# Half of one field's gathers replaced by a look-up in ten slices of its table, with a new order on TensorE

## The diff under test

Field 26 (12500 rows) moves to the front of the gathered fields. In tiles 3, 5, ... 15 it is not gathered: its table is loaded into SBUF as ten slices of 1250 rows, split there into three bf16 parts (TensorE subtracts, ScalarE copies), and looked up by 30 matmuls and one for the candidates; the one-hot matrices of the ten slices come from two ScalarE activations per such tile. In odd tiles VectorE, not TensorE, sums the third chunk of pairs. The maxima read their candidates with a stride (field, candidate, dimension instead of field, dimension, candidate), so the tables keep their own order. TensorE's and ScalarE's work has a new order inside a window.

```diff
+SLICES = VOCABS[SLICED] // (ROWS * SLOTS)
+SLICED_ROUND, SLICED_COL = 3, 320
+FIRST_SLICED = 3
+SLICE_ROUNDS = [(0, 3), (3, 3), (6, 3), (9, 1)]
...
-TURN_SUMS = 3
+TURN_SUMS = 2
...
# SyncE
+            rows_of_slices = tables[SLICED].rearrange("(s p c) d -> p s (c d)", p=ROWS, c=SLOTS)
+            sp.dma_start(table[0:EVEN, :, :], rows_of_slices[0:EVEN, :, :]).then_inc(table_loaded, 16)
+            sp.dma_start(table[EVEN:ROWS, :, :], rows_of_slices[EVEN:ROWS, :, :]).then_inc(table_loaded, 16)
...
# GpSimd
+                        if f == SLICED and t >= FIRST_SLICED and t % 2 == FIRST_SLICED % 2:
+                            continue
...
# VectorE
                 nc.vector.tensor_reduce(
-                    emb_at(t, SMALL_PLACE + first, n).rearrange("p a x -> p (a x)"),
-                    bank[:, from_bank, 0:width_of(r)].rearrange("p (x c) -> p x c", c=CANDS[first]),
+                    emb_at(t, SMALL_PLACE + first, n).rearrange("p a (f d) -> p (a f) d", d=D),
+                    bank[:, from_bank, 0:width_of(r)].rearrange("p (f c d) -> p f d c", c=CANDS[first], d=D),
                     AX.X, ALU.max).then_inc(picked, 1)
...
-                sum_pairs(t, place, SUM_AT, PAIR_AT[5])
+                sum_pairs(t, place, SUM_AT + (1 - place) * P, PAIR_AT[5])
...
# TensorE, in look_up
+                if apart and r == SLICED_ROUND:
+                    look = bank[:, to_bank, SLICED_COL:SLICED_COL + SLOTS * D]
+                    at = TEN_FIELDS.index(SLICED) * SLOTS * D
+                    nc.tensor.matmul(look, named_ten[0:ten_rows, bass.ts(t, P)],
+                                     far_ten[0:ten_rows, at:at + SLOTS * D], start=True, stop=False)
+                    for k in range(SLICES):
+                        for i in range(PARTS):
+                            mm = nc.tensor.matmul(look, sliced[:, k, :], slice_parts[:, i, k, :],
+                                                  start=False, stop=(k == SLICES - 1 and i == PARTS - 1))
...
# TensorE: one round of the split (4 rounds, in the windows of tiles 0 and 1)
+                nc.tensor.matmul(left, ident[0:ROWS, 0:ROWS], tab[:, slice_cols_of(r)], start=True, stop=False)
+                pe.wait_ge(slice_firsts, r + 1)
+                nc.tensor.matmul(left, minus_ident_bf[0:ROWS, 0:ROWS],
+                                 slice_parts[:, 0, first:first + n, :].rearrange("p s x -> p (s x)"),
+                                 start=False, stop=True).then_inc(slice_rests, 1)
...
# TensorE's window, without the parts for tiles 0 and 1
+                if place == 1:
+                    sum_chunk(t - 1, 1 - place, 2, GROUP1_STEP)
+                elif before > 1:
+                    layer2(t - 2)
                 if before > 0:
-                    sum_chunk(t - 1, 1 - place, 2, GROUP1_STEP)
                     turn_sums(t - 1, 1 - place, loads)
-                if before > 1:
-                    layer2(t - 2)
-                if before > 0:
-                    layer1(t - 1, 1 - place, 0)
-                if before > 1:
-                    layer3(t - 2)
-                if look:
-                    look_up_rounds(t + 1, 1 - place, (2, 3))
+                if look:
+                    look_up_rounds(t + 1, 1 - place, (2, 3), apart)
+                if before > 1:
+                    if place == 1:
+                        layer2(t - 2)
+                    else:
+                        layer3(t - 2)
                 sum_chunk(t, place, 0, SMALL_STEP)
                 if before > 0:
-                    layer1(t - 1, 1 - place, 1)
+                    if before > 1 and place == 1:
+                        layer3(t - 2)
+                    layer1(t - 1, 1 - place, 0)
...
# ScalarE, once per sliced tile
+                nc.scalar.activation(
+                    sliced[:].rearrange("p s (j n) -> p s j n", n=SUB),
+                    sids[0:ROWS, :].rearrange("p (j s n) -> p s j n", s=SLICES, n=SUB),
+                    ACT.Abs, bias=minus_row[0:ROWS, :]).then_inc(slices_apart, 1)
...
+                nc.scalar.activation(at, at, ACT.Relu, bias=one[0:ROWS, :], scale=-1.0).then_inc(slices_made, 1)
```

More of the change, by code:

```diff
@@ L23 @@
           1250, 125000, 1000, 1250, 1250, 1250, 1250, 1000, 1000, 1250, 12500, 125000, 12500, 125000, 125000, 125000]
[L26 to L30, removed]
+SLICED = 26
+LOOKED = [f for f in range(F) if VOCABS[f] == 1250] + [f for f in range(F) if VOCABS[f] == 1000]
+LARGE = [SLICED] + [f for f in range(F) if f not in LOOKED + [SLICED]]
+FIELDS = LOOKED + LARGE
+S = len(LOOKED)
+TENS = sum(VOCABS[f] == 1250 for f in LOOKED)
 EIGHTS = S - TENS
+SMALL = [SLICED] + LOOKED
+TEN_FIELDS = LOOKED[0:TENS] + [SLICED]
 ROWS = 125
-CANDS = [VOCABS[f] // ROWS for f in SMALL]
+CANDS = [VOCABS[f] // ROWS for f in LOOKED]
 CAND_AT = [sum(CANDS[:i]) for i in range(S + 1)]
@@ L125, in dlrm_tower @@
         parts = sb("parts", [ROWS, PARTS, N_CANDS * D], BF16)
-        ids_flat = sb("ids_flat", [P, S, SUB], I32)
-        groups_int = sb("groups_int", [P, S, SUB], I32)
+        slice_parts = sb("slice_parts", [ROWS, PARTS, SLICES, SLOTS * D], BF16)
+        ids_flat = sb("ids_flat", [P, len(SMALL), SUB], I32)
+        groups_int = sb("groups_int", [P, len(SMALL), SUB], I32)
         groups_f16 = sb("groups_f16", [P, S, SUB], F16)
+        slices_f16 = sb("slices_f16", [P, SLICES, SUB], F16)
+        sids = sb("sids", [P, SLICES * P], F16)
+        sliced = sb("sliced", [ROWS, SLICES, P], BF16)
         gids = sb("gids", [P, 2, S * P], F16)
@@ L139, in dlrm_tower @@
         cand_int = sb("cand_int", [P, SLOTS], I32)
[L140 to L145, removed]
+        field_int = sb("field_int", [P, len(TEN_FIELDS), SLOTS], I32)
+        place_int = sb("place_int", [P, len(TEN_FIELDS) * SLOTS], I32)
+        same_field = sb("same_field", [P, len(TEN_FIELDS) * SLOTS])
+        same_place = sb("same_place", [P, len(TEN_FIELDS) * SLOTS])
+        others = sb("others", [P, len(TEN_FIELDS) * SLOTS], BF16)
+        far_ten = sb("far_ten", [P, len(TEN_FIELDS) * D * SLOTS], BF16)
         far_eight = sb("far_eight", [P, EIGHTS * D * CANDS[TENS]], BF16)
@@ L207, in dlrm_tower @@
         onehot_made = sem("onehot_made")
+        table_loaded = sem("table_loaded")
+        slice_firsts = sem("slice_firsts")
+        slice_rests = sem("slice_rests")
+        slice_seconds = sem("slice_seconds")
+        slice_thirds = sem("slice_thirds")
+        slices_stored = sem("slices_stored")
+        sids_loaded = sem("sids_loaded")
+        slices_apart = sem("slices_apart")
+        slices_made = sem("slices_made")
         looked = sem("looked")
@@ L269, in sums_done, with slice_cols_of @@
             return SUMS * t + k + 1
+        def slice_cols_of(r):
+            first, n = SLICE_ROUNDS[r]
+            return slice(first * SLOTS * D, (first + n) * SLOTS * D)
         def rounds_done(t, r):
@@ L276, in stretches_done, with sliced_before, first_group_landed @@
             return len(STRETCHES) * (t - 1) + k + 1
+        def sliced_before(t):
+            return (t - FIRST_SLICED) // 2
+        def first_group_landed(place, lands):
+            if place == FIRST_SLICED % 2:
+                return (GROUPS[0] - 1) * lands + FIRST_SLICED // 2
+            return GROUPS[0] * lands
         block = ctx.enter_context(nc.Block())
@@ L282, in load_tables @@
             for i in range(first + skip, first + (count or n)):
-                rows = tables[SMALL[i]].rearrange("(p x) d -> p (x d)", x=CANDS[i])
+                rows = tables[LOOKED[i]].rearrange("(p x) d -> p (x d)", x=CANDS[i])
                 at = slice(CAND_AT[i] * D, CAND_AT[i + 1] * D)
@@ L317, in _ @@
             sp.dma_start(b2_sb[:], b2).then_inc(w_loaded, 16)
+            sp.wait_ge(tab_copied, 2 * len(ROUNDS))
+            rows_of_slices = tables[SLICED].rearrange("(s p c) d -> p s (c d)", p=ROWS, c=SLOTS)
+            table = tab[:, 0:SLICES * SLOTS * D].rearrange("p (s x) -> p s x", s=SLICES)
+            sp.dma_start(table[0:EVEN, :, :], rows_of_slices[0:EVEN, :, :]).then_inc(table_loaded, 16)
+            sp.dma_start(table[EVEN:ROWS, :, :], rows_of_slices[EVEN:ROWS, :, :]).then_inc(table_loaded, 16)
             sp.wait_ge(first_onehot, 1)
             load_gids(2)
+            sp.wait_ge(slices_stored, 16)
             for t in range(2, TILES):
@@ L324, in _ @@
                     load_gids(t + 1)
+                    if t + 1 >= FIRST_SLICED and t % 2 == 0:
+                        if t + 1 > FIRST_SLICED:
+                            sp.wait_ge(slices_apart, sliced_before(t + 1))
+                        load_sids(t + 1)
                 sp.wait_ge(summed, chunks_done(t - 2, CHUNKS - 1))
@@ L394, in _ @@
             dve.wait_ge(others_steps, 3)
-            for far, fields, n in ((far_ten, TENS, SLOTS), (far_eight, EIGHTS, CANDS[TENS])):
-                nc.vector.tensor_copy(far[:].rearrange("p (f d c) -> p f d c", d=D, c=n),
```

(135 more changed lines are left out.)

86 lines of the change are left out of this document (57 added, 29 removed).

## The computation

```python
e = jnp.stack([tbl_0[ids[:, 0]], ..., tbl_31[ids[:, 31]]], axis=1)       # (2048, 32, 16), float32
z = jnp.sum(e[:, row, :] * e[:, col, :], axis=2)                          # 496 pairs, row < col
h = jnp.concatenate([z, dense_ctx], axis=1)                               # (2048, 512)
h = jnp.maximum(h @ W_top1 + b_top1, 0.0)
h = jnp.maximum(h @ W_top2 + b_top2, 0.0)
y = h @ W_top3
```

## The kernel as it stood

| what | before |
|---|---|
| time, median of 3 runs | 316.15 us (315.53 to 316.4) |
| time of the profiled execution | 315.12 us |
| its span | 313.3 us |
| TensorE matmuls busy | 276.1 us (88%) |
| VectorE busy | 248.6 us (79%) |
| of that, VectorE's 96 maxima | 53.2 us |
| ScalarE busy | 146.1 us (47%) |
| GpSimd busy | 228.4 us (73%) |
| chain that ended last | GpSimd 71%, issue 23% |

### One profiled run, no edit

The page is one execution under the profiler, slowest core; times in us unless marked ns, Lnnn a source line. Parts: engine busy times, 40 slices in busy tenths (PEclk is TensorE's granted clock), DMA queues, the critical chain, the costliest instruction groups (busy, mean ns, idle before and its releaser), DMA issues.

```text
span 313.3 us, 7424 instructions
## 1 busy us (share of the span) xinstructions
PE 276.1 (88%) x2748; PEld 260.7 (83%) x2748; DVE 248.6 (79%) x326; ACT 146.1 (47%) x311; POOL 228.4 (73%) x250
## 2 busy tenths in 40 slices
PE   0685789999999999999997998979979797998796
PEld 0284789999999999999997987879879796997695
DVE  6679989988898898886876949768696776949563
ACT  2967284555545464635362644427254262313312
POOL 6777777777777777777777777777777777777750
PEclk9956699999999999999999999999999999999999
DMA  6693003020303030202030210303002000000000
GB/s 147 156 314 117 7 10 81 8 80 6 81 11 79 6 79 7 79 6 79 7 79 6 51 35 7 79 7 79 6 7 79 6 7 7 8 8 6 8 8 1
DMA packets 19036, 14.51 MB, mean 46 GB/s; under 512 B 9727, under 2 KB 16461, under 8 KB 19022
## 3 DMA queue, kind: packets, MB, share of 16 engines
q1 hardware_dynamic: 10284, 11.69, 12.0%
q0 software_dynamic: 7680, 1.98, 7.6%
q10 hardware_dynamic: 1058, 0.66, 0.7%
HBM read 14.24 MB, written 0.08 MB: 46 GB/s over the span
## 4 chain that ended last, share of the span: by engine, by line
POOL 71%; issue 23%; DVE 2%; DMA 1%; PE 1%; POOLq 0%; ACT 0%; ACTq 0%
POOL emb L363 71%; DVE prod L482 1%; DMA emb<-tbl,idx 1%; DVE z_last L510 1%; DMA idx<-ids 1%; PE bank L796 1%; POOLq L114 0%; PE bank L773 0%; PE bank L804 0%; DVE h2T L603 0%; PE bank L663 0%; DVE prod L491 0%; ACT zT L974 0%; ACT y L892 0%; ACT bank L868 0%
## 5 line engine op out<-in xcount | busy, mean ns | idle before, releaser
L363 POOL DMA_INDIRECT emb<-tbl,idx x240 | 227.2, 947 | 73.9 <-issue 72.9
L482 DVE TENSOR_TENSOR prod<-emb,bank 128x1904 f32<-128x1904 f32 (+5 forms) x51 | 94.4, 1853 | 39.1 <-DMA emb<-tbl,idx 39.1
L656 PE MATMUL bank<-ident,prod 128*128 128x128 f32 x768 | 97.1, 280 | 2.0 <-DVE prod L491 1.5
L656 PEld LDWEIGHTS bank<-ident,prod 128*128 128x128 f32 x768 | 90.9, 196 | 2.4 <-DVE prod L491 1.7
L638 PE MATMUL bank<-parts,onehot 125*128 125x160 bf16 (+1 forms) x816 | 81.2, 234 | 0.0
L638 PEld LDWEIGHTS bank<-parts,onehot 125*128 125x128 bf16 x816 | 65.8, 101 | 0.3
L676 PE MATMUL bank<-zT,w_sb 128*128 128x128 f32 x480 | 63.6, 276 | 1.5 <-ACT zT L875 1.5
L676 PEld LDWEIGHTS bank<-zT,w_sb 128*128 128x128 f32 x480 | 58.2, 192 | 2.0 <-ACT zT L875 2.0
L463 DVE TENSOR_REDUCE emb<-bank 128x480 f32 (+5 forms) x96 | 53.2, 585 | 5.8 <-PE bank L638 5.1
L635 PE MATMUL bank<-far_ten,named_ten 100*128 100x160 bf16 x160 | 39.6, 247 | 19.7 <-DVE emb L463 13.1
L473 DVE TENSOR_TENSOR prod<-bank,emb 128x2176 f32<-128x2176 f32 x16 | 38.7, 2419 | 4.1 <-ACT bank L861 4.0
(11 more groups left out here) (71 smaller groups left out, 132.0 us busy)
## 6 DMA issues: line engine op xcount, KB each, us to landing
gids<-small_ids_f SPq DMA_DIRECT2D x16, 544.0 KB
emb<-tbl,idx POOLq DMA_INDIRECT x240, 2.4
w_sb<-w SPq DMA_DIRECT2D x1, 1024.0 KB
w_sb<-w SPq DMA_DIRECT2D x1, 512.0 KB
tab<-tbl SPq DMA_DIRECT2D x7, 56.0 KB
tab<-tbl SPq DMA_DIRECT2D x5, 70.0 KB
tab<-tbl ACTq DMA_DIRECT2D x5, 70.0 KB
z_last<-dense SPq DMA_DIRECT2D x16, 8.0 KB, 1.6
```

The costliest lines, as they stand in the source:

```text
L363: nc.gpsimd.indirect_dma_start(emb[:, t, at:at + D], None, tables[f], bass.IndirectOffsetOnAxis(ap=idx[:, t, f:f + 1], axis=0)).then_inc(d ...
L482: return nc.vector.tensor_tensor(prod[:, at * D:(at + n * a) * D].rearrange("p (j i d) -> p j i d", j=n, d=D), strided(emb_at(t, PLACES[g] ...
L656: mm = nc.tensor.matmul(bank[:, Z_BANK + place, c * P:(c + 1) * P], v[:, d, :], ident[:], start=(d == 0), stop=(d == D - 1), is_transpose= ...
```

## On the chip

| what | before | after |
|---|---|---|
| time, median of 8 runs | 316.08 us (315.53 to 316.4) | 327.82 us (326.99 to 328.66) |
| span of the profiled execution | 313.3 us | 326.3 us |
| chain that ended last | GpSimd 71%, issue 23% | TensorE 57%, VectorE 15%, issue 13% |
| last gather starts | 302.2 us | 293.0 us |

The account below looks back on a forecast made before the run. GpSimd's issue of gathers was taken to bound the kernel: 316.15 us - 8.8 for seven gathers removed + 0.6 for leftover backlog = 308.0 us, range 306.3 to 313.5.

Parts of the forecast that it names:

- the gathers' 8.8 us: GpSimd's gather issue: seven gathers removed at 1.252 us each, 8.8 us off the path that sets the end.
- +1.5 us per pair of tiles: TensorE: at most 3.2 us of added matmuls, less 2.0 for 16 transposes gone, plus 0.3 for one turn.
- 31.7 us a pair: VectorE: 2 x 14.55 us plus 2.6 for 128 more pair sums and one more pick.
- The step from work to pace: TensorE: two tiles take 2 x 16.11 + 1.5 = 33.7 us, fitting within 36.3 us for 29 gathers.
- count 0.6 us for what may be left: End of the kernel: the other engines' backlog lasts until nearly the end; 0.6 us added for its remainder.
- some microseconds: TensorE in the first two tiles: the work added by splitting the table into parts, with no exact size.
- The strongest way to be slower: VectorE: strided maxima cost 1.4 times today's 3.3 us a tile, about 37 us a pair; slower overall 0.12.
- the 324 us of that rival: End time if costlier strided maxima made VectorE, not the gathers, set the pace; slower overall had chance 0.12.

## Afterwards

### Why the prediction was wrong

The main cause: the look-up that replaces the seven gathers, with the new order around it, costs TensorE more than its slack against the gathers allows. TensorE was already behind, and now it sets the end instead of GpSimd. Tile 3 starts 12.8 us later than before (11.0 in another execution of the same start), and each pair of tiles then takes 35.3 us, against 36.3 us for its gathers, so that only about 1 us a pair of the delay is ever paid back. With the seven gathers issued again the changed kernel took 327.05 us, the same as its 327.82. Taken away one at a time, 27 of the 30 slice matmuls were worth 13.3 us (314.51 us left), the new order from tile 2 on 8.2 us (319.63 us) and the split's subtractions on TensorE 7.4 us (320.42 us). With those matmuls and the subtractions both left out it took 308.93 us, below the 315.42 us of the kernel before. In the changed kernel the gathers' 8.8 us were saved, and nothing was waiting for them.

- That GpSimd's gathers set the end of the kernel before, and that seven fewer are worth 8.8 us there, was right. The last gather starts 9.2 us earlier. With the split's subtractions and 27 of the 30 slice matmuls left out, 6.5 us of it show in the time. That the last tile's work behind the last gather stays as it was did not hold even there: it took 13.1 us instead of 11.1.
- The "+1.5 us per pair of tiles" for TensorE's work was near: 33.39 - 32.19 = 1.20 us. For VectorE 31.7 us a pair was forecast, and 30.89 measured.
- The step from work to pace failed. The forecast took the work of two tiles, 33.7 us, for their time, because TensorE had had no waits before. But the change also reorders TensorE, and the pair took 35.33 us: 1.93 us of waits for VectorE's maxima and for ScalarE. With the order of before put back from tile 2 on, the same work took 34.10 us a pair and the kernel 319.63 us. The added sum on VectorE explains 1.10 us of wait, but it also frees TensorE of 1.51 us; given back to TensorE, it made the kernel slower, 330.09 us. So the slack of a pair, 2 x 18.78 - 32.19 = 5.4 us before, lost 1.25 us with the gather, 1.20 to work and 1.93 to waits, and 1.0 was left.
- The step "count 0.6 us for what may be left" of the backlog failed more. The backlog was seen and never worked out, though the trace before had it. A tile of 15 gathers takes 15 x 1.252 = 18.78 us. Tile 15's product at 289.34 us stood at the gathers' pace; 12 tiles of 18.78 us before that, tile 3's would have stood at 64.0, and it stood at 75.86: a backlog of 11.9 us before. The split was put at "some microseconds"; the delay at tile 3 was 12.8. That makes 24.7 us, and six pairs pay back 6 x (36.31 - 35.32) = 5.9, so 18.7 us are left. Measured: six fewer gathers put tile 15's product at 289.34 - 7.5 = 281.8 us, and it started at 299.62, 17.8 us behind. Even at the forecast's own 33.7 us a pair, only 6 x 2.6 = 15.6 of the 24.7 us would have been paid back: the forecast needed a start that cost under 4 us.
- Why the split costs that much: it stands ahead of the first window's look-ups and waits there 1.7 us (by its code for the table), then 2.8 and 1.0 us for ScalarE, which had waited 6.1 us for ids queued behind the table. Its work is more than "some microseconds" too: by the starts of its matmuls, its four rounds hold TensorE for about 4.2 us (at a granted clock of 0.50 to 0.70), then 2.3, 2.2 and 1.0 us, 9.7 in all. Without it on TensorE, tile 3's product came 8.2 us earlier and the time was 320.42 us. How the rest of the 12.8 us divides, among the ids behind the table, the order of tile 1 and the slice matmuls of tile 3's look-up, was not taken apart.
- The strongest way to be slower was named wrongly. The strided maxima cost next to nothing: the 96 of them took 54.0 us instead of 53.2, and those of 480 candidates took 648 ns on average before and after. That the end came near the 324 us of that rival is luck: it came by another road.

### What to carry to other kernels

Where the engine that sets the end is fed by nobody and the others start late, work out the backlog at one tile and the slack of each pass, and divide: an exchange that takes work off the pacing engine pays only if the others still catch up before the last tile. Price a new order by waits, not by work: an engine that reaches a look-up before the reader of its buffer is done has gained nothing. And do not put a one-time preparation ahead of the first tiles' work; to put its transfer behind the small loads that those tiles need is the next thing to try, and was not tried here.

### What the runs showed of the hardware

- While the table's transfer on SyncE's queue was under way (700 KB and 81 KB, issued at 20.1 and 20.6 us), other transfers were slow: ids issued behind it at 24.0 us took 7.5 us to land, and the gathers that GpSimd issued between 20 and 30 us took a median of 6.3 us to land instead of the 2.4 us of the kernel before, which loads the same weights but no such table. No run left the table out. The Trainium skill, "DMA: Bandwidth & Descriptors", section "Issuing engines are not separate DMA queues", says that DMAs from different engines run on the same 16 DMA engines and interleave; the trace agrees, with 6.3 against 2.4 us.
- Maxima over candidates that lie 16 floats apart in PSUM take as long as over adjacent ones: 648 ns for 128x480 floats in both. The Trainium skill, "VectorE: DVE Perf Modes", section "Mode 1× (REGULAR) — the baseline", says that fp32, unusual strides and PSUM operands all work in this mode; that the stride costs no time here is what the 648 ns show.
